# Order of the weight loads, the sorted-row loads, the expert gathers and the stores in an eight-core attention-and-expert kernel

## The edit

It does these things:

- Wkp is issued behind the statistics of group 0, Wk's first half behind those of group 2 and its second half behind group 3, Wqp and half of Wq behind group 6 (it was group 4), the other half of Wq behind group 7.
- Wv is issued once the first-part sums of group 4 are done, ahead of the first four loads of sorted rows; it was behind them.
- TensorE makes 8 of the fold's products ahead of the sums of group 4; it was 4.
- At a step the gathers stand ahead of the store.
- The output buffer `yb` holds two whole chunks. VectorE's first and last operation on it and the store are done once for a chunk of 1024 columns, at every second step. The store uses the sorted row numbers `xi`; the second index table `oi` is gone.
- The buffer space comes from x: NX = 7 instead of 8. A chunk's load into a freed buffer is issued when the chunk 7 ahead of it is stored.

The core of the diff:

```diff
-NX = 8
+NX = 7
-        yb = sb("yb", [128, 2 * 512], F32)
+        yb = sb("yb", [128, 2 * D], F32)
-            for hh in range(2):
-                g.dma_start(out=ew[hh][:],
-                            in_=w_h["wkp"][:, hh * 4096:(hh + 1) * 4096]).then_inc(d_w["wkp"], 16)
-            for q in range(4):
-                g.dma_start(out=wk_sb[:, q * 2048:(q + 1) * 2048],
-                            in_=w_h["wk"][:, q * 2048:(q + 1) * 2048]).then_inc(d_wk[q], 16)
...
             for gr in range(NGRP):
                 row_stats(gr)
-                if gr == 4:
+                if gr == 0:
+                    for hh in range(2):
+                        g.dma_start(out=ew[hh][:],
+                                    in_=w_h["wkp"][:, hh * 4096:(hh + 1) * 4096]
+                                    ).then_inc(d_w["wkp"], 16)
+                if gr in (2, 3):
+                    for q in (2 * gr - 4, 2 * gr - 3):
+                        g.dma_start(out=wk_sb[:, q * 2048:(q + 1) * 2048],
+                                    in_=w_h["wk"][:, q * 2048:(q + 1) * 2048]
+                                    ).then_inc(d_wk[q], 16)
+                if gr == 6:
...
                     load_wq(0)
                     load_wq(1)
-                if gr == 6:
-                    load_wq(2)
-                    load_wq(3)
+            load_wq(2)
+            load_wq(3)
+            g.wait_ge(p_sum, 5)
+            g.dma_start(out=W["wv"][:], in_=w_h["wv"]).then_inc(d_w["wv"], 16)
...
             for c in range(4):
                 load_x(c)
-            g.dma_start(out=W["wv"][:], in_=w_h["wv"]).then_inc(d_w["wv"], 16)
...
-                hc = n - OLAG
-                if 0 <= hc < NHC:
-                    g.wait_ge(v_out, hc + 1)
-                    store(hc)
-                    if hc % 2 == 1 and hc // 2 + NX < NC:
-                        load_x(hc // 2 + NX)
                 hc = n - 1
                 if 2 <= hc < NHC:
                     g.wait_ge(p_E, hc - 1)
                     gather(hc, 0)
                     if hc + 2 < NHC:
                         gather(hc + 2, 1)
+                hc = n - OLAG
+                if 0 <= hc < NHC and hc % 2 == 1:
+                    g.wait_ge(v_out, hc // 2 + 1)
+                    store(hc // 2)
+                    if hc // 2 + NX < NC:
+                        load_x(hc // 2 + NX)
...
-            fold(0, wkp_sb, wk_sb, d_wk, 0, 4)
+            fold(0, wkp_sb, wk_sb, d_wk, 0, 8)
             chunk_sums(4)
             chunk_sums_T(3)
-            fold(0, wkp_sb, wk_sb, d_wk, 4, 12)
+            fold(0, wkp_sb, wk_sb, d_wk, 8, 12)
...
                 hc = n - OLAG
                 if 0 <= hc < NHC:
-                    c, k, b = hc // 2, hc % 2, hc % 2
-                    y = yb[:, b * 512:b * 512 + 512]
-                    xs = xb[c % NX][:, k * 512:k * 512 + 512]
-                    v.wait_ge(d_x[c % NX], 16 * (c // NX + 1))
-                    if hc >= 2:
-                        v.wait_ge(d_out[b], 16 * (hc // 2))
-                    at_y = own.inc(v.scalar_tensor_tensor(
-                        out=y, in0=xs, scalar=rstd[:, c:c + 1],
-                        in1=bo_b[:, k * 512:k * 512 + 512], op0=ALU.mult, op1=ALU.add))
+                    c, k = hc // 2, hc % 2
+                    yc = yb[:, (c % 2) * D:(c % 2) * D + D]
+                    y = yc[:, k * 512:k * 512 + 512]
+                    if k == 0:
+                        v.wait_ge(d_x[c % NX], 16 * (c // NX + 1))
+                        if c >= 2:
+                            v.wait_ge(d_out[c % 2], 16 * (c // 2))
+                        at_y = own.inc(v.scalar_tensor_tensor(
+                            out=yc, in0=xb[c % NX][:], scalar=rstd[:, c:c + 1],
+                            in1=bo_b[:], op0=ALU.mult, op1=ALU.add))
...
-                    v.wait_ge(v_sg, hc + 1)
-                    own.tell(v.tensor_tensor(out=y, in0=y, in1=xs, op=ALU.add), v_out, hc + 1)
+                    if k == 1:
+                        v.wait_ge(v_sg, hc + 1)
+                        own.tell(v.tensor_tensor(out=yc, in0=yc, in1=xb[c % NX][:],
+                                                 op=ALU.add), v_out, c + 1)
```

More of the change, by code:

```diff
@@ L35 @@
 C_BK, C_BQ, C_BV, C_BKP, C_BQP, C_PS, C_G, C_B = range(8)
-T_POW, T_REV, T_LANE, T_OUT, T_IOTA, T_N = 0, 6, 12, 14, 16, 48
+T_POW, T_REV, T_LANE, T_IOTA, T_N = 0, 6, 12, 14, 46
 class Own:
@@ L239, in build_program @@
         wo_f = [b[:, h * 2048:(h + 1) * 2048].bitcast(F32)
-                for b in (ew[4], ew[5]) for h in range(2)] + [xb[k][:] for k in range(4, 8)]
+                for b in (ew[4], ew[5]) for h in range(2)] + [xb[k][:] for k in range(3, 7)]
         wo_mean = retT[1][:].bitcast(F32)
@@ L244, in build_program @@
         xp = [W["wv"][:, q * 2048:(q + 1) * 2048].bitcast(F32) for q in range(4)] \
-            + [xb[k][:] for k in range(4)] \
-            + [xnT[k][:].bitcast(F32) for k in range(3)] + [km[:]] \
-            + [xb[k][:] for k in range(4, 8)]
+            + [xb[k][:] for k in range(3)] \
+            + [xnT[k][:].bitcast(F32) for k in range(3)] + [km[:]] + [yb[:, D:2 * D]] \
+            + [xb[k][:] for k in range(3, 7)]
         def wkp_sb(j, a, b):
@@ L353, in gather, with store @@
                     oob_is_err=False).then_inc(d_ew[home(hc, x)], 16)
-            def store(hc):
-                b = hc % 2
+            def store(c):
+                b = c % 2
                 g.indirect_dma_start(
-                    out=out_rows, out_offset=IndirectOffsetOnAxis(oi[:, hc:hc + 1], 0),
-                    in_=yb[:, b * 512:b * 512 + 512], in_offset=None,
-                    element_offset=0, bounds_check=or_reg,
+                    out=out_h, out_offset=IndirectOffsetOnAxis(xi[:, c:c + 1], 0),
+                    in_=yb[:, b * D:b * D + D], in_offset=None,
+                    element_offset=0, bounds_check=xr_reg,
                     oob_is_err=False).then_inc(d_out[b], 16)
@@ L399, in gpsimd_program @@
                         gather(hc + 2, 1)
-            g.wait_ge(d_out[0], 16 * (NHC // 2))
-            g.wait_ge(d_out[1], 16 * (NHC // 2))
+                hc = n - OLAG
[4 more added lines that the diff above has]
+                        load_x(hc // 2 + NX)
+            g.wait_ge(d_out[0], 16 * (NC // 2))
+            g.wait_ge(d_out[1], 16 * (NC // 2))
         def tensor_program(t):
@@ L667, in scalar_program @@
                 row_out(gr)
-            for q in range(4):
+            for q in range(8):
                 fold_out(q)
             row_out(4)
-            for q in range(4, 12):
+            for q in range(8, 12):
                 fold_out(q)
@@ L991, in vector_program @@
             own.tell(i, v_eidx, 1)
-            o3 = oi[:].rearrange("p (q k) -> p k q", k=2)
-            for k in range(2):
-                own.inc(v.tensor_scalar(out=o3[:, k], in0=par_i, scalar1=256.0,
-                                        scalar2=tab[:, T_OUT + k:T_OUT + k + 1],
-                                        op0=ALU.mult, op1=ALU.add))
             own.wait()
```

7 lines of the change are left out of this document (1 added, 6 removed).

## What the kernel has to compute

```python
xn = layernorm(x)
# attention-like branch, per batch element
key, value, query = xn@Wk.T+bk, xn@Wv.T+bv, xn@Wq.T+bq
key_phase   = tanh(key@Wkp.T+bkp)*phase_scale
query_phase = tanh(query@Wqp.T+bqp)*phase_scale
mem_real = cumsum over 64 rows of value*cos(key_phase)
mem_imag = cumsum over 64 rows of value*sin(key_phase)
retrieved = (mem_real*cos(query_phase)+mem_imag*sin(query_phase))/sqrt(D)
s = xn + layernorm(retrieved, ln_g, ln_b)@Wo.T + bo
# expert branch: 128-row chunks, a 6-bit hash of the chunk's mean picks experts e1 and e2
ffn = 0.5*(xn_chunk@E[e1] + xn_chunk@E[e2])      # 64 experts of 1024x1024
out = x + s*silu(ffn)
```

## Where the time went without the edit

| | us |
|---|---|
| median of 3 runs | 1009.0 (1004.78 to 1011.61) |
| the profiled execution | 1005.94 |
| its span on the slowest core, core 6 | 1003.6 |
| spans of the other cores | 973.1 to 1003.5 |
| first K product of the main loop on core 6 | begins at 176.68 |
| TensorE busy, share of the span | 839.6, 84% |

### Profiler output for the unedited kernel

How to read it: one execution, slowest core, us unless ns; L and a number is a source line. 1 busy time by engine, 2 the same in 40 slices (tenths; PEclk the granted TensorE clock), 3 DMA queues, 4 the chain that set the end, 5 groups by cost and what they waited for, 6 DMA issues and landing times.

```text
span 1003.6 us, 17767 instructions; the slowest of 8 cores (973.1 to 1003.6 us)
## 1 busy us (share of the span) xinstructions
PE 839.6 (84%) x5964; PEld 531.8 (53%) x5964; DVE 722.0 (72%) x977; ACT 629.5 (63%) x917; POOL 374.4 (37%) x307
## 2 busy tenths in 40 slices
PE   0629988788978989888989899879999888999973
PEld 0114434656655556555756566556676455666631
DVE  3297563378976669766979968876989867679973
ACT  0101324788876668676878868776887677677730
POOL 3012105014443435433535444534445433343532
PEclk9958999899999899999999999999999899899987
DMA  8999908993999999996786988998999999976881
GB/s 276 204 252 316 151 1 173 180 192 73 194 180 189 193 179 171 189 196 122 149 188 137 172 165 143 185 192 167 195 165 214 198 185 187 181 140 123 134 149 42
DMA packets 36600, 171.70 MB, mean 171 GB/s; under 512 B 8480, under 2 KB 8608, under 8 KB 23072
## 3 DMA queue, kind: packets, MB, share of 16 engines
q0 software_dynamic: 31184, 153.12, 81.0%
q1 hardware_dynamic: 5328, 17.45, 5.3%
HBM read 327.83 MB, written 16.78 MB: 343 GB/s over the span
## 4 chain that ended last, share of the span: by engine, by line
PE 41%; DMA 31%; DVE 11%; issue 8%; ACT 4%; POOL 3%; SPq 1%; DVEq 0%; ACTq 0%; POOLq 0%
DMA ew<-ew,eidx 27%; PE E_ps L613 14%; PE K_ps L594 5%; PE Q_ps L594 5%; DMA xb<-x 4%; PE O_ps L554 4%; PE V_ps L594 3%; POOL xb L341 2%; PE K_ps L462 2%; PE Q_ps L462 2%; PE V_ps L462 2%; DVE work L1041 1%; DVE bst L762 1%; DVE work L1026 1%; ACT work L722 1%
## 5 line engine op out<-in xcount | busy, mean ns | idle before, releaser
L613 PE MATMUL E_ps<-ew,xnT 128*128 128x512 bf16 x1024 | 253.6, 405 | 74.8 <-DMA ew<-ew,eidx 73.3
L349 POOL DMA_INDIRECT ew<-ew,eidx x128 | 199.9, 1562 | 112.5 <-PE E_ps L613 67.8
L613 PEld LDWEIGHTS E_ps<-ew,xnT 128*128 128x128 bf16 x1024 | 103.7, 103 | 205.7 <-issue 111.4
L357 POOL DMA_INDIRECT out<-yb,oi x64 | 67.1, 1048 | 354.4 <-DVE yb L1104 333.4
L1076 DVE SCALAR_TENSOR_TENSOR work<-km,work 128x1024 f32<-128x1024 f32 x64 | 78.5, 1226 | 104.6 <-ACT km L728 103.5
L1041 DVE TENSOR_TENSOR_SCAN work<-mask,work 128x1024 f32<-128x1024 bf16 x64 | 146.7, 2292 | 4.4
L594 PE MATMUL K_ps<-xnT,wck_sb 128*128 128x256 bf16 x1024 | 123.5, 274 | 1.8 <-ACT work L712 1.0
L594 PE MATMUL Q_ps<-xnT,wcq_sb 128*128 128x256 bf16 x1024 | 125.0, 276 | 0.0
L594 PE MATMUL V_ps<-xnT,wv_sb 128*128 128x256 bf16 x1024 | 122.9, 273 | 0.0
L554 PE MATMUL O_ps<-wo_sb,retT 128*128 128x512 bf16 x512 | 120.9, 379 | 1.2 <-DVE yb L1094 1.2
L594 PEld LDWEIGHTS V_ps<-xnT,wv_sb 128*128 128x128 bf16 x1024 | 100.7, 98 | 24.7
(11 more groups left out here) (192 smaller groups left out, 1014.4 us busy)
## 6 DMA issues: line engine op xcount, KB each, us to landing
xb<-x SPq DMA_DIRECT2D x16, 512.0 KB, 12.1
wv_sb<-x SPq DMA_DIRECT2D x8, 512.0 KB, 12.0
xnT<-x SPq DMA_DIRECT2D x6, 512.0 KB, 29.4
ew<-wo POOLq DMA_DIRECT2D x4, 512.0 KB, 8.5
xb<-wo POOLq DMA_DIRECT2D x4, 512.0 KB, 18.2
ew<-wkp POOLq DMA_DIRECT2D x2, 1024.0 KB, 34.7
wcq_sb<-wk POOLq DMA_DIRECT2D x4, 512.0 KB, 49.2
ew<-wqp POOLq DMA_DIRECT2D x2, 1024.0 KB, 13.8
```

The costliest lines, as they stand in the source:

```text
L349: g.indirect_dma_start(out=ew[home(hc, x)][:], out_offset=None, in_=ew_h, in_offset=IndirectOffsetOnAxis(eidx[:, q:q + 1], 0), element_off ...
L613: i = t.matmul(E_ps[:, :], xnT_of(hc // 4, j, h), ew[home(hc, x)][:, j * 512:(j + 1) * 512], start=(x == 0 and j == 0), stop=(x == 1 and j ...
```

## Timing with the edit

New time over old: 0.9631, so faster.

| | before | changed |
|---|---|---|
| median of 4 runs | 1007.99 us | 970.76 us (967.74 to 974.20) |
| ratio to before | | 0.9631, 95% interval 0.9582 to 0.9679 |
| profiled execution | 1005.94 us | 972.08 us |
| span of the slowest core | 1003.6 us, core 6 | 970.5 us, core 7 |

The change takes 37 us off (34 between the two profiled executions).

What follows compares the result with a forecast made beforehand. The prediction saw TensorE and the DMA engines bounding the kernel in turns. 1005.9 - 7.5 - 20 + 1 = 979.4 us on the profiled execution, 982.5 on the median, said as 983; range 964 to 1003.

Steps and rivals of the forecast that it cites:

- first part: Before the main loop: weights issued behind the groups let the scaling start at 46.7 instead of 54.25, gain 7.5 us (0 to 10).
- gathers ahead of the store: Main loop: gathers leaving sooner at 8 places where unskipped runs start, gain 20 us (0 to 38).
- 1024 columns in the loop: Main loop: wider VectorE operations and one store issue less per chunk, counted as 0.
- tail: Very end: last addition and last store over 1024 columns, less the first operation on y, +1 us.
- The lag: Main loop: gathers expected 0.8 us behind E's end at every step, from 3.5 at even and 6.4 at odd steps.
- It doesn't do what it says: Rival, main loop: gathers still leave late because POOL hangs in the previous step's store wait, 999.5 us; no chance of its own.
- bound by the transfers all the same: Rival, main loop: unskipped runs use up any lead, loop gains 0 to 5 us, 999.5 us, chance 0.20.
- The neighbour: Main loop: one core's gain in busy DMA time slows its pair core by about 9%, taking 22 us to 20.
- both lie beside other work: 0: Main loop: 0.42 us less VectorE work per chunk and 1.03 us less POOL store issue are hidden, gain 0.
- rows and stores late: Rival, main loop: with 7 buffers, x loads behind gathers come late and stop ScalarE or VectorE, +50, 1033 us, chance 0.05.
- POOL's issues beside VectorE: Main loop: gather issues beside VectorE's work can cost 1.5 us more, 12 us at 8 places; not counted, kept for the range.
- a weight is late: Rival, before the loop: a late weight eats the 7.5 us and 5 more, 995 us, chance 0.10.

Runs made afterwards that it cites:

- e10_old_start: Changed kernel with the earlier first part put back (weights at once, Wv behind sorted rows, 4 fold products first): 979.97 us, 0.9733 of the kernel before.
- e9_lag3: Changed kernel with three small `pow` operations on POOL between the wait for E and the gathers: 1002.88 us, 0.9972 of the kernel before.
- e5_store_later: Changed kernel with store and load of x issued one step later, ahead of the gathers and the wait for TensorE: 976.72 and 982.83 us, no ratio.
- e3_store_first: Changed kernel with store and load of x back ahead of the gathers in the same step: 991.41 us, 0.9821 of the kernel before.
- e1_gathers_first: Kernel before with only the gathers moved ahead of the wait for VectorE, store and load of x: 989.74 us, 0.9794 of the kernel before.
- e8_four_halves: Changed kernel's first part, gather order and 7 x buffers, but 512-column operations and stores from four half-chunk output buffers, against the kernel before: 988.34 us, no ratio.
- e7_no_gathers: Changed kernel with every gather from chunk 2 on skipped, so nearly all expert transfers are left out: 922.7 us, 0.9096 of the kernel before.

## Looking back

### Why the prediction was near, and what it had wrong

| term | forecast | measured |
|---|---|---|
| first part | -7.5 | -6.4 by the first K product; 6.8 undone in `e10_old_start` |
| gathers ahead of the store | -20 (0 to -38) | with the wide buffer -25.4 over 8 cores, -34.4 on core 6 |
| 1024 columns in the loop | 0 | without the wide buffer the loop gains 14 (cores 4 to 7), with it 23 to 27 |
| tail | +1 | -1.8 on core 6 |
| 7 buffers of x | 0 | no wait of line 626 or 1083 for x in the loop of core 6 |

**The lag.** Every sign that the forecast named for it is in the trace: POOL waits for TensorE, a gather leaves 0.8 us behind E, line 341 is off the chain, the DMA share is above 0.92. "It doesn't do what it says" and "bound by the transfers all the same" fall with them.

**What an earlier gather is worth.** This term was mis-sized. Between 2.1 us a place for busy engines and 4.8 at most I took the value near the busy row, because a run of unskipped chunks shows a DMA share of 1.02. The measured 25 to 34 us are 3.2 to 4.3 us a place. `e9_lag3` shows that a lag is not swallowed: 5.2 to 5.4 us more of it, on average, made the loop 27 to 31 us longer, at an average DMA share over the loop of 0.93 before the edit. I had read the share of 1.0 inside a run as if the engines would make up for a late start of it.

The forecast also had the parts of the value wrong. It counted 2.1 us of each place, 17 of its 22 us, for the bytes of the store and the load of x that no longer stand ahead of the gathers; `e5_store_later` puts them back ahead and loses nothing. That the 20 came near the 14 to 25 us measured is in part luck.

The lag alone doesn't carry the whole gain either. On core 6 before, it was 3.5 and 6.4 us at steps of usual length but 0.8 behind most steps that a late expert had stretched: 3.3 on average over the 60 steps, 2.5 above today's. At the average price of `e9_lag3`, 5 to 6 us for each, that is 13 to 15 us, and the loop gained 34 there (27 as the mean of cores 4 to 7). `e3_store_first` is alike: a mean lag of 2.3 us, 1.5 above, would cost 8 to 9 us, and it cost some 20. Either the first microseconds of a lag cost more than the later ones, or it counts that in these two kernels store and load of x are issued behind E's end and right ahead of the late gathers, which is so neither in `e5_store_later` nor in `e9_lag3`. No run tells the two apart, and the cause of the rest stays open.

**The neighbour.** I took off 9% for what one core's gain would cost its pair. The two windows of the earlier trace rows for cores 6 and 7, now:

```profile
300.00:350.00 50.00, 41.25 (x278) 25.23 (x279) 32.22 (x39) 31.11 (x45) 12.94 (x10) 0.90 1.01 176
...
300.00:350.00 50.00, 46.45 (x358) 31.72 (x356) 43.06 (x49) 41.34 (x61) 19.95 (x16) 1.00 1.01 189
```

176 and 189 GB/s in place of 191 and 176: the same sum, 365 to 367, shared the other way. So this pair with both cores at full share stays at one rate, while core 3 of the changed kernel, beside a neighbour at a share of 0.67, has more in the same window, as before:

```profile
300.00:350.00 50.00, 43.92 (x338) 29.67 (x337) 37.57 (x43) 37.52 (x54) 19.76 (x14) 1.00 1.02 211
```

Over the whole loop both cores of the pair gained all the same, 34 and 25 us, since they used time in which the engines had stood still. No give-back can be seen in the sum. The Trainium skill (HBM Reference, Specifications (TRN2)) says that both cores of a pair get about 358 GB/s each when both stream, and one alone more. The profile's count of memory traffic agrees in size: core 7 read 327.83 MB and wrote 16.78 MB, 355 GB/s over its span.

**The step that failed: "both lie beside other work: 0".** For the 1024 columns I counted only instructions. I named the cover of the moved gathers (VectorE is told soon enough) but not who waits for what was moved behind them. The store lands 5 us later (16.4 for 11.4 in `e1_gathers_first`), and with two half-chunk buffers VectorE then waits 92 us for stores and TensorE 28 us for VectorE. The two whole chunks of `yb` are what keeps this out, some 10 us of the result. The rival "rows and stores late" had the right place, the store behind the gathers, but with the changed kernel's own buffers it doesn't happen: on core 6 line 626 and line 1083 show no wait for a transfer in the loop. Stores take 15.2 us to land (median) and loads of x 17.6, and there is room for both. My 0 for this part was thus wrong by some 10 us, and most of it is the depth of the buffer (`e8_four_halves`). The 20 for the gathers were near the 14 that they bring without the wide buffer and short of the 25 that they bring with it.

**POOL's issues beside VectorE.** I kept 1.5 us a place for a gather issued beside VectorE's work. The groups of core 6, before and then changed, say the reverse:

```profile
L349 POOL DMA_INDIRECT ew<-ew,eidx x128 | 199.9, 1562 | 112.5 <-PE E_ps L613 67.8 <-issue 35.0 <-PE Q_ps L462 7.5
L357 POOL DMA_INDIRECT out<-yb,oi x64 | 67.1, 1048 | 354.4 <-DVE yb L1104 333.4 <-issue 13.4 <-PE E_ps L613 5.4
```

```profile
L349 POOL DMA_INDIRECT ew<-ew,eidx x128 | 154.9, 1210 | 437.3 <-PE E_ps L612 394.2 <-issue 33.3 <-PE Q_ps L461 9.8
L357 POOL DMA_INDIRECT out<-yb,xi x32 | 69.6, 2174 | 22.0 <-issue 13.8 <-DVE yb L1100 8.0 <-DVE stat_c L1062 0.3
```

A gather's issue fell from 1562 to 1210 ns and a store's rose from 1048 to 2174; it isn't the store's width, as those of 512 columns took 1833 ns in `e8_four_halves`. The slow issue has moved to the store, where nothing waits. The timelines of core 6 show what it waits out. This is a line from before and one from now:

```profile
489.27 2.29 DVE L1041 TENSOR_TENSOR_SCAN work<-mask,work 128x1024 f32<-128x1024 bf16 x1
...
474.95 2.29 DVE L1035 TENSOR_TENSOR_SCAN work<-mask,work 128x1024 f32<-128x1024 bf16 x1
```

The load of x at 489.80 began inside the first of these running sums of VectorE and took 2.58 us, the store at 475.46 inside the second and took 2.60; both ended 0.8 us behind it. So did each issue of that core's loop that began inside one, 58 before and 35 now, while one that began just ahead of it took 1.0 us, though VectorE worked beside it too. The Trainium skill (SBUF — State Buffer, SBUF: two separate sides) has GpSimd blocked from writing descriptors while a VectorE operation holds their shared port; the trace agrees in kind, with these 0.8 us, and the 8 us that this rule alone would have left of the 20 were wrong, because the stall falls on another instruction.

**The first part.** The mechanism is as described. Of 7.5 us, 6.4 arrived over the 8 cores and 6.9 on core 6: the sums of Wo were themselves done 1.3 us later than before (46.70 for 45.42), so the scaling began 6.2 us sooner. No product of the first fold waited for Wk on core 6, and the rival "a weight is late" fell.

**The tail.** On core 6 it went from 19.3 us (E's end 984.36 to the span's end) to 17.5, where I had +1. The last store's issue stood 8.3 us behind E's end before and 8.8 after; from that issue to the end of the span it took 10.9 us (992.68 to 1003.6) and now 8.7 (952.69 to 961.4), with twice the bytes. Why a store of 1024 columns ends sooner wasn't tried.

### What to carry to other kernels

When an instruction is moved ahead in a queue, price both ends: what leaves sooner, and what now lands later and who holds a buffer for it; here the second was worth some 10 us of the loop's 25. A DMA share near 1 inside a busy stretch does not make an early issue worthless: at a share of 0.93 over the loop, 5 us of added lag cost some 30. So look at what the issuing engine waits for, and take waits for anything but the freed buffer out from ahead of the transfer. Measure a lag over all steps and not at one: in `e9_lag3` it was 4.55 us at one step and 6.8 at the one before.

### What the runs showed of the hardware

- Two cores of a pair at full DMA share got 365 to 367 GB/s into SBUF together in the same window, split 191 and 176 before and 176 and 189 after; core 3, beside a neighbour at a share of 0.67, got 209 and 211.
- A DMA issue on POOL that began while VectorE's `TENSOR_TENSOR_SCAN` over 1024 columns (2.29 us) ran ended 0.8 us behind its end, in all 58 cases of core 6's loop before and all 35 now, for gathers, stores and loads alike; one that began before it took 1.0 us.
- The 5121 matmuls of core 7's loop kept TensorE busy for 692 us at a mean granted clock of 0.96 (before), 687 at 0.97 (changed) and 669 at 0.99 (`e7_no_gathers`), with 75, 56 and 8 us of idle time.
- The span ended 8.7 us after the issue of the last store of 1024 columns began, and 10.9 us after that of 512 columns.
